# Attention over heads: the first sum as identity products on TensorE, products two tiles ahead, biases in wider products

### What does this kernel compute?

```python
q = x @ Wq + bq                                  # x: (4, 1024, 128), normed and modulated
kv = (x @ Wdown + bdown) @ Wup + bup             # latent of 32
q = q.reshape(B, T, 16, 8)
k, v = jnp.split(kv.reshape(B, T, 16, 16), 2, axis=-1)
# apply_rope turns q and k of a token by the same angle
att = jnp.einsum('bthd,btgd->bthg', q, k) / jnp.sqrt(8.)
att = jax.nn.softmax(att, axis=-1)
out = jnp.einsum('bthg,btgd->bthd', att, v)
return out.reshape(B, T, 128) @ Wout + bout      # then x = x + ga * this
```

### What was edited?

The first sum leaves VectorE: for each of the 8 elements of a head TensorE multiplies the identity by the 256 products of that element and accumulates the eight in PSUM. The products are therefore laid out with the element outermost, and k is stored like v. GpSimd's share goes from 13 and 13 heads to 11 and 10; VectorE has the rest. The first product is begun two tiles ahead, with three or four buffers where there were two or three. The bias of q is a row of the product with the latent, which now is 384 columns wide; the bias of the output, times the gate, is added by ScalarE, which also applies the gate, and VectorE adds the outcome to x. The latent and the output share a PSUM tile, the latent begins one tile earlier, and the weights are loaded during the norm, which is now called from this stage.

```diff
-    POOL1, POOL2 = 13, 13
+    POOL1, POOL2 = 11, 10
...
+        def weights(sp):
+            for dst, name in ((wq[:, :], "h1_wq"), (wqkv[:, :, :], "h1_wqkv"), (wdown[:, :], "h1_wdown"),
+                              (wo[:, :], "h1_wo")):
+                sp.dma_start(dst, ins[name]).then_inc(loaded, 16)
+            sp.wait_ge(loaded, 16 * 4)
+        adaln(c, 1, SA, CA, weights)
...
         def product1(eng, q, n, h0, h1):
-            k = qk[:, n % 3, 1, :].rearrange("p (g d) -> p g d", d=HD)
-            shape = [P, h1 - h0, HEADS, HD]
-            q = q[:, h0 * HD:h1 * HD].rearrange("p (h d) -> p h d", d=HD)
-            return eng.tensor_tensor(pr1[:, n % 2, h0:h1, :, :], q.unsqueeze(2).to_broadcast(shape),
-                                     k.unsqueeze(1).to_broadcast(shape), ALU.mult)
+            shape = [P, HD, h1 - h0, HEADS]
+            q = q[:, h0 * HD:h1 * HD].rearrange("p (h d) -> p d h", d=HD)
+            return eng.tensor_tensor(pr1[:, n % 3, :, h0:h1, :], q.unsqueeze(3).to_broadcast(shape),
+                                     kd[:, n % 4, :, :].unsqueeze(2).to_broadcast(shape), ALU.mult)
...
+                def scores(n):
+                    pe.wait_ge(pool1, n + 1)
+                    pe.wait_ge(share1, n + 1)
+                    if n >= 2:
+                        pe.wait_ge(e_ready, n - 1)
+                    for d in range(HD):
+                        mm = nc.tensor.matmul(sc_ps[:, n % 2, 0:HEADS * HEADS], c.ident[:, :],
+                                              pr1[:, n % 3, d, :, :].rearrange("p h g -> p (h g)"), start=(d == 0),
+                                              stop=(d == HD - 1))
+                    mm.then_inc(red1, 1)
...
                 for n in range(KT + 1):
+                    if n + 1 < KT:
+                        scores(n + 1)
+                    if n + 3 < KT:
+                        project(n + 3)
                     if n:
                         turn_back(n - 1)
-                    if n % NQ == 1 and n // NQ + 1 < NT:
+                    if n % NQ == 0 and n // NQ + 1 < NT:
                         latent(n // NQ + 1)
-                    if n + 2 < KT:
-                        project(n + 2)
                     if n and n % NQ == 0:
                         out(n // NQ - 1)
...
+                def gated(u):
+                    act.wait_ge(o_mm, u + 1)
+                    nc.scalar.activation(lat_o_ps[:, :], lat_o_ps[:, :], ACT.Identity, bias=c0[:, u:u + 1],
+                                         scale=c.mod[:, 1, GA, u:u + 1]).then_inc(o_ready, 1)
...
-                def reduce1(n):
-                    dve.wait_ge(pool1, n + 1)
-                    dve.wait_ge(share1, n + 1)
-                    if n >= 2:
-                        dve.wait_ge(e_ready, n - 1)
-                    nc.vector.reduce_sum(scores_of(n), pr1[:, n % 2, :, :, :], AX.X).then_inc(red1, 1)
...
                 own1(0)
+                own1(1)
                 for n in range(KT + 1):
                     if n < KT:
-                        reduce1(n)
-                        if n + 1 < KT:
-                            own1(n + 1)
                         maximum(n)
                         shift(n)
...
                     if n < KT:
                         own2(n)
                         denominators(n)
+                    if n + 2 < KT:
+                        own1(n + 2)
```

More of the change, by code:

```diff
@@ L1289, in sem @@
             return s.enter_context(nc.semaphore(f"h1_{name}"))
-        wq, wkv = sb("wq", [P, P]), sb("wkv", [33, 2, P])
-        bq, bout, one = sb("bq", [1, P]), sb("bout", [1, P]), sb("one", [1, TILE])
-        wdown, wo = sb("wdown", [P, 32]), sb("wo", [P, P])
+        wq, wqkv, wdown, wo = sb("wq", [P, P]), sb("wqkv", [33, 3, P]), sb("wdown", [P, 32]), sb("wo", [P, P])
+        loaded, set_ = sem("loaded"), sem("set")
+        def weights(sp):
[3 more added lines that the diff above has]
+            sp.wait_ge(loaded, 16 * 4)
@@ L1294, in stage_head_attention @@
+        adaln(c, 1, SA, CA, weights)
         lat = sb("lat", [33, 2, TILE])
-        qk, vd = sb("qk", [P, 3, 2, P]), sb("vd", [P, 3, HD, HEADS])
-        pr1, pr2 = sb("pr1", [P, 2, HEADS, HEADS, HD]), sb("pr2", [P, 2, HEADS, HD, HEADS])
+        q, kd, vd = sb("q", [P, 4, P]), sb("kd", [P, 4, HD, HEADS]), sb("vd", [P, 4, HD, HEADS])
+        pr1, pr2 = sb("pr1", [P, 3, HD, HEADS, HEADS]), sb("pr2", [P, 2, HEADS, HD, HEADS])
         e = sb("e", [P, 2, HEADS, HEADS])
         mx, den, rden = sb("mx", [P, HEADS]), sb("den", [P, HEADS]), sb("rden", [P, 2, HEADS])
-        on, y = sb("on", [P, 2, P]), sb("y", [P, 2, TILE])
@@ L1300, in stage_head_attention @@
-        qkv_ps = psum("qkv_ps", [P, 2, 4, P])
-        lat_ps, y_ps, o_ps, sum_ps = (psum(n, [P, TILE]) for n in ("lat_ps", "y_ps", "o_ps", "sum_ps"))
+        on, y, c0 = sb("on", [P, 2, P]), sb("y", [P, 2, TILE]), sb("c0", [P, NT])
+        qkv_ps = psum("qkv_ps", [P, 3, 4, P])
+        lat_o_ps, y_ps, sum_ps = (psum(n, [P, TILE]) for n in ("lat_o_ps", "y_ps", "sum_ps"))
         sc_ps = psum("sc_ps", [P, 2, TILE])
-        (loaded, set_, lat_mm, lat_ready, qkv_mm, qkv_ready, pool1, share1, red1, max_done, s_ready, e_ready, pool2,
-         share2, den_done, rden_done, red2, on_ready, turned, y_ready, o_mm, x_ready) = (sem(n) for n in (
-             "loaded", "set", "lat_mm", "lat_ready", "qkv_mm", "qkv_ready", "pool1", "share1", "red1", "max_done",
+        (lat_mm, lat_ready, qkv_mm, qkv_ready, pool1, share1, red1, max_done, s_ready, e_ready, pool2,
+         share2, den_done, rden_done, red2, on_ready, turned, y_ready, o_mm, o_ready, x_ready) = (sem(n) for n in (
+             "lat_mm", "lat_ready", "qkv_mm", "qkv_ready", "pool1", "share1", "red1", "max_done",
@@ L1306, in stage_head_attention @@
              "s_ready", "e_ready", "pool2", "share2", "den_done", "rden_done", "red2", "on_ready", "turned", "y_ready",
-             "o_mm", "x_ready"))
+             "o_mm", "o_ready", "x_ready"))
         def scores_of(n):
@@ L1326, in stage_head_attention @@
         with nc.Block() as block:
[L1327 to L1331, removed]
             @block.tensor
@@ L1337, in latent @@
                         pe.wait_ge(lat_ready, u)
-                    nc.tensor.matmul(lat_ps[0:32, :], wdown[:, :], c.h_t[:, u * TILE:(u + 1) * TILE], start=True,
+                    if u >= 3:
+                        pe.wait_ge(x_ready, u - 2)
+                    nc.tensor.matmul(lat_o_ps[0:32, :], wdown[:, :], c.h_t[:, u * TILE:(u + 1) * TILE], start=True,
                                      stop=True).then_inc(lat_mm, 1)
@@ L1344, in project @@
                         pe.wait_ge(lat_ready, u + 1)
-                    if n >= 2:
-                        pe.wait_ge(share2, n - 1)
-                    ps, here = qkv_ps[:, n % 2, :, :], lat[:, u % 2, j * P:(j + 1) * P]
+                    if n >= 3:
+                        pe.wait_ge(share2, n - 2)
+                    ps, here = qkv_ps[:, n % 3, :, :], lat[:, u % 2, j * P:(j + 1) * P]
                     nc.tensor.matmul(ps[:, 0, :], c.h_t[:, n * P:(n + 1) * P], wq[:, :], start=True, stop=False,
                                      skip_group_check=True)
-                    nc.tensor.matmul(ps[:, 0, :], one[:, 0:P], bq[:, :], start=False, stop=True, skip_group_check=True)
-                    nc.tensor.matmul(ps[:, 1:3, :], here, wkv[:, :, :], start=False, stop=True,
+                    nc.tensor.matmul(ps[:, 0:3, :], here, wqkv[:, :, :], start=False, stop=True,
                                      skip_group_check=True).then_inc(qkv_mm, 1)
+                def scores(n):
[8 more added lines that the diff above has]
+                    mm.then_inc(red1, 1)
                 def turn_back(n):
@@ L1362, in out @@
                     pe.wait_ge(y_ready, u + 1)
+                    pe.wait_ge(lat_ready, min(u + 3, NT))
                     if u:
                         pe.wait_ge(x_ready, u)
-                    nc.tensor.matmul(o_ps[:, :], wo[:, :], y[:, u % 2, :], start=True, stop=False)
-                    nc.tensor.matmul(o_ps[:, :], bout[:, :], one[:, :], start=False, stop=True).then_inc(o_mm, 1)
-                pe.wait_ge(loaded, 16 * 6)
+                    nc.tensor.matmul(lat_o_ps[:, :], wo[:, :], y[:, u % 2, :], start=True, stop=True).then_inc(o_mm, 1)
                 pe.wait_ge(set_, 2)
@@ L1372, in _ @@
                 project(1)
+                project(2)
+                scores(0)
                 for n in range(KT + 1):
+                    if n + 1 < KT:
+                        scores(n + 1)
+                    if n + 3 < KT:
+                        project(n + 3)
                     if n:
                         turn_back(n - 1)
-                    if n % NQ == 1 and n // NQ + 1 < NT:
+                    if n % NQ == 0 and n // NQ + 1 < NT:
                         latent(n // NQ + 1)
-                    if n + 2 < KT:
-                        project(n + 2)
```

(63 more changed lines are left out.)

### What does the profiler show before the change?

The page is one execution under the profiler, slowest core; times in us unless marked ns, Lnnn a source line. Parts: engine busy times, 40 slices in busy tenths (PEclk is TensorE's granted clock), DMA queues, the critical chain, the costliest instruction groups (busy, mean ns, idle before and its releaser), DMA issues. The chain is left out here.

```text
span 2524.0 us, 31564 instructions
## 1 busy us (share of the span) xinstructions
PE 1892.3 (75%) x11422; PEld 1137.2 (45%) x11489; DVE 1448.0 (57%) x2089; ACT 875.1 (35%) x1571; POOL 1071.7 (42%) x684
## 2 busy tenths in 40 slices
PE   5888888765999455558881498879715799878799
PEld 3333333222359222227661266679702466537554
DVE  0589898996641688876452365623225466635134
ACT  2655556432321311133230333535404245354221
POOL 0768686860000588851656333154275112011320
PEclk9899999998985555566895699679957799876799
DMA  4434333431000000002242100212221566413011
GB/s 166 140 127 143 126 142 127 148 119 68 1 1 1 3 0 0 1 0 84 73 84 57 31 1 1 100 44 66 48 53 45 126 156 164 112 34 133 25 60 59
DMA packets 100376, 181.14 MB, mean 72 GB/s; under 512 B 18105, under 2 KB 66117, under 8 KB 96030
## 3 DMA queue, kind: packets, MB, share of 16 engines
q1 hardware_dynamic: 89921, 158.09, 19.8%
q0 software_dynamic: 10304, 21.04, 3.7%
HBM read 139.87 MB, written 38.90 MB: 71 GB/s over the span
## 5 line engine op out<-in xcount | busy, mean ns | idle before, releaser
L2991 POOL TENSOR_TENSOR ma_dbu<-ma_dtu,ma_bsb 128x1024 f32<-128x1024 f32 x128 | 300.9, 2357 | 116.6 <-DVE ma_state L3029 116.5
L3029 DVE TENSOR_TENSOR_SCAN ma_state<-ma_da_ps,ma_dbu 128x1024 f32<-128x1024 f32 x128 | 292.2, 2283 | 65.6 <-ACT ma_da_ps L2838 65.2
L2706 PE MATMUL ma_y_ps<-ma_hc,ident 128*128 128x512 f32 x512 | 246.8, 604 | 1.1 <-DVE ma_hc L3038 1.1
L1317 POOL TENSOR_TENSOR h_pr<-h_qk 128x1664 f32<-128x1664 f32 x32 | 117.5, 3673 | 305.2 <-ACT h_vd L1398 305.2
L2838 ACT ACTIVATE ma_da_ps<-ma_dt,ma_a 128x512 f32<-128x512 f32 x256 | 169.4, 685 | 164.8 <-DVE ma_state L3029 164.5
L554 POOL DMA_INDIRECT m_got<-slots_back,m_index x128 | 121.5, 949 | 107.2 <-ACTq L549 68.8
L3038 DVE TENSOR_TENSOR ma_hc<-ma_state,ma_c_ps 128x1024 f32<-128x1024 f32 x128 | 156.2, 1220 | 16.1 <-PE ma_c_ps L2691 10.7
L2448 DVE TENSOR_REDUCE L3a_neg<-L3a_mx_ps 128x4 f32<-128x512 f32 x128 | 88.0, 688 | 100.5 <-PE L3a_mx_ps L2279 100.3
L591 PE MATMUL m_c_tr_ps<-ident,m_both 128*128 128x128 f32 x64 | 17.8, 435 | 159.7 <-DVE m_both L578 159.7
L2706 PEld LDWEIGHTS ma_y_ps<-ma_hc,ident 128*128 128x128 f32 x512 | 98.7, 193 | 84.9 <-issue 64.5
L2691 PE MATMUL ma_c_ps<-ma_bc,ma_pick 96*128 96x512 bf16 x256 | 78.7, 389 | 73.2 <-DVE ma_hc L3038 73.1
(11 more groups left out here) (408 smaller groups left out, 4494.2 us busy)
## 6 DMA issues: line engine op xcount, KB each, us to landing
ma_bsb<-ma_b_rows SPq DMA_DIRECT2D x128, 512.0 KB, 3.6
m_w<-in_m_w SPq DMA_DIRECT2D x6, 2048.0 KB, 12.5
slots_back<-m_out SPq DMA_DIRECT2D x38, 256.0 KB, 2.4
L3a_q<-L_q_parts SPq DMA_DIRECT2D x48, 192.0 KB
L3a_k<-L_k_parts SPq DMA_DIRECT2D x48, 192.0 KB
L_out<-L3a_o_sb SPq DMA_DIRECT2D x32, 256.0 KB, 3.5
slots_sent<-r_rows SPq DMA_DIRECT2D x24, 256.0 KB, 2.5
spread<-zeros SPq DMA_DIRECT2D x4, 1024.0 KB, 10.1
```

The lines of the kernel that those rows point to most:

```text
L1317: return eng.tensor_tensor(pr1[:, n % 2, h0:h1, :, :], q.unsqueeze(2).to_broadcast(shape), k.unsqueeze(1).to_broadcast(shape), ALU.mult)
L2706: mm = nc.tensor.matmul(y_ps[:, t, :], c.ident[:, :], hc[:, n % 2, part_of(t)], start=False, stop=(j % NS == NS - 1))
L2991: tt(dbu[:, n % 3, :], dtu[:, h, :], bsb[:, n % 4, :], ALU.mult).then_inc(S["dbu_ready"], 1)
L3029: nc.vector.tensor_tensor_scan(state[:, n % 2, :], da_of(n).rearrange("p t n -> p (t n)"), dbu[:, n % 3, :], 0.0, ALU.mult, ALU.add).then_ ...
```

### What were the times without the change?

| | |
|---|---|
| median of 3 runs | 2523.16 us (2510.88 to 2523.5) |
| profiled execution | 2525.91 us, span 2524.0 us |
| mean granted TensorE clock | 0.819 of full speed |
| busy over the span | PE 75%, DVE 57%, ACT 35%, POOL 42% |
| this stage | first product begins at 844.0 us, last addition to x at 1115.4 us |

### What was predicted before the run?

GpSimd and VectorE, nearly full and working in turn, bound the stage at 8.3 us per tile; 6.2 saves 67 us, plus most of 7.3 at the start, less some 9: net 65, so 2458 us, range 2438 to 2488.

### What happened to the run time?

The edit saved 2.7% of the run time.

The kernel takes 2452.43 us (2442.7 to 2457.93, four runs) against 2519.5 us before: a ratio of 0.9734, interval 0.9692 to 0.9776, or 67 us less. The profiled execution after took 2442.7 us, span 2440.9 us, mean granted clock 0.872.

What follows compares the result with a forecast made beforehand.

Steps and rivals of the forecast that it cites:

- The clock: TensorE in this stage: saturated products should raise its granted clock from 0.50, as a busy stretch elsewhere was granted 1.00.
- The rival: TensorE's clock stays at 0.50: about 11 us per tile, 86 us more, about 2605 us; slower was given 0.05.
- 6.2 us per tile: Stage pace after the change, from about 8.3 us, with GpSimd, VectorE and TensorE overlapping at about 6 us each.
- VectorE's five heads more: VectorE's products: 640 elements gained, at most 0.93 us per tile, against 2.25 us lost with the first sum.
- The wait for the latent every fourth tile goes: Stage loop: with products two tiles ahead, the wait in every fourth tile was to vanish; no separate size given.
- Removes most of the 7.3 us: Stage start: loading the weights behind the norm was to remove most of TensorE's 7.3 us wait.
- 2.1 x 32 = 67 us: Whole stage: 2.1 us saved per tile over 32 tiles, 67 us.
- The corrections outside it: Beside the pace: most of 7.3 us saved at the start, some 9 us given back for fill, gating and late clock.

### Why the prediction came out right, and where its steps missed

**The main cause.** From the first to the last maximum, a stretch of 31 tiles, the stage went from 251.9 to 191.1 us. With the order, the buffers and the wider bias products of the change, but the first sum (over the 8 elements of a head) on VectorE in its old layout and the old split, it took 226.1 us: 25.8 us come from these. How much of that is the look-ahead is not shown; in the changed kernel, one tile of look-ahead in place of two cost 15.0 us. With the sum on TensorE too, but the old split, 207.4 us: 18.7 us more. With GpSimd's heads cut to 11 and 10, 191.1 us: 16.3 us. So the larger part, 35 of 61 us, hangs on the sum leaving VectorE. It took GpSimd as well: ahead of the 18.7 us both engines were full (VectorE busy 127.52 and GpSimd 130.00 of 130 us), and behind them GpSimd still was, with VectorE at 95.36. The pace could fall because the sum on TensorE allows a layout in which GpSimd's first product takes 3.17 in place of 3.70 us, and then because the freed VectorE took heads from GpSimd.

**The clock: as forecast.** The forecast rested on TensorE rising from half clock under the new products. It was granted 0.50 in a busy stretch of 10 us near the stage's start, and 0.97 in mid-stage; with the sum put back on VectorE it stayed at 0.50. The rival, a clock that stays at 0.50 with 11 us per tile on TensorE, did not come about (its 86 us on 2523 would make 2609 us, not 2605). The eight products of a tile took 3.62 us at full clock where 3.8 was estimated.

**6.2 us per tile: right as a total (6.16), with luck.** The loads of the engines were taken as about 6 us each, and 0.2 us added. GpSimd's were scaled by heads to 3.11 + 2.83 = 5.94; they are 2.71 + 2.88 = 5.60, since the first product costs 1.93 ns per element in the new layout and 2.21 in the old. VectorE's five heads more, 640 elements, were put at 0.93 us at most; they cost 0.61: its two products take 0.767 and 0.944 us now, and took 0.557 and 0.543 before. The row of the second one before:

```profile
L1323 DVE TENSOR_TENSOR h_pr<-h_e,h_qkv_ps 128x384 f32<-128x384 f32 x32 | 17.4, 543 | 0.4 <-ACT h_e L1407 0.4
```

Against these smaller loads stands a wait that the forecast did not have: with the output product of a finished group moved behind the next tile's sum, the stretch took 178.6 us, 5.76 per tile, which is near GpSimd's 5.60. The two misses, some 0.3 us of load and 0.4 us of wait, nearly cancel.

The Trainium skill, "GPSIMD Engine Reference", section "Elementwise — side-by-side cycle accounting", has about 2.6 cycles per element for an operation of two tensors (there an addition), at the 1.2 GHz of its section "Specifications"; by that 1664 elements are an estimated 3605 ns. The old layout agrees within 3% (3673 to 3701 ns); the new one, at 3170 ns, is below it, and the measurement decides.

**"The wait for the latent every fourth tile goes": missed.** Where the sum stays on VectorE and the rest of the change is kept, every fourth interval is still longer, 7.73 against 7.13 us, where it was 10.05 against 7.7; an earlier latent alone, in the kernel before, moved the long interval to another tile and left the time as it was (ratio 0.9988, 0.9963 to 1.0013). In the changed kernel a wait of the same period stood up elsewhere: TensorE takes latent and output product ahead of the next tile's sum, the output product waits 1.24 us for ScalarE's copy, and VectorE then waits for the sum, 1.52 us in three of seven groups and 3.21 us in two, 13.3 us in all. The first interval of a group is 7.25 to 8.95 us in all but the last, the others mostly 5.5 to 6.1. Moving the output product behind the sum brought it to 5.65 to 5.69 us and the stretch down by 12.5 us; the whole kernel, 2447.9 us, is not told apart from 2452.43.

**"Removes most of the 7.3 us" at the start: missed.** From the load of ScalarE's table to the first product on GpSimd took 9.8 us before (834.28 to 844.05) and 7.3 after (830.59 to 837.92): 2.4 us. The weights no longer end TensorE's wait, but it still waits 5.1 us, now until VectorE has set up the stage's constants. In both kernels 3.6 us of this wait pass ahead of the table's load, while VectorE ends the norm, so the weights could give back no more than the other 3.7 us.

**The total.** 2.1 x 32 = 67 us was forecast from the pace, and 61 us came in 31 intervals. The corrections outside it, 7 us less at the start and 9 us more for fill, gating and clock, were to be 2 us more together and came out as 1 us less (62.0 us for the whole stage), with 2.4 of the 7 us at the start. The predicted 65 us and the measured 67 agree within the interval, 56 to 78 us of 2519.5; the stage itself shows 62, and the rest is not shown to come from the change.

### What carries over to other kernels?

When two engines are both nearly full, taking work off one helps only as far as the other gets shorter too: with the sum moved and the old split kept, VectorE was idle for 35 of 130 us behind a full GpSimd, and the redrawn split brought another 16.3 us. Look also at what a move does to the layout of the data on the other engines; here GpSimd's shorter product, 0.53 us in each of 31 intervals, was as large as the redrawn split. An engine that newly lies on the path brings its in-order waits with it: place products that wait for another engine behind the ones that others wait for (12.5 us here).

### What did the runs show of the hardware?

The same product of 1664 elements on GpSimd took 3.70 us with the head's element innermost, and 3.17 us with it outermost, with VectorE busy 95.36 of 130 us beside it (3.170 us) and with it nearly full, 127.93 of 130 (3.171 us). The other way round, VectorE's sum of 2048 values took 2.28 us over the innermost axis and 3.65 us over the outermost, whose steps are 1024 bytes. The Trainium skill, "SBUF — State Buffer", section "Door 1: The DMA port swizzle", says that accesses which cross to a new line of 16 bytes pay a penalty; the 3.65 us agree with it in direction, and no run here varies the step further.

TensorE's clock fell behind some short waits and not behind others of the same length. In the kernel after, the output product waits 1.23 to 1.24 us for ScalarE's copy in six groups. Behind two of these waits the granted clock fell from 1.00 to 0.50; behind the other four it stayed at 1.00. First a group where it fell, in windows (stretch, length, busy us of PE, PEld, DVE, ACT and POOL, granted clock, DMA), then the output product and the sum of a group where it stayed (start, length):

```profile
920.00:926.00 6.00, 5.33 (x20) 2.96 (x18) 5.81 (x9) 0.95 (x5) 6.00 (x3) 1.00 0.00 0
926.00:930.00 4.00, 2.97 (x5) 1.68 (x6) 3.93 (x6) 1.26 (x3) 4.00 (x2) 0.65 0.01 4
```

```profile
902.24 1.12 PE L1377 MATMUL h_lat_o_ps<-h_y,h_wo 128*128 128x512 f32 x2 [1.24 <-ACT h_y L1428]
903.20 3.62 PE L1360 MATMUL h_sc_ps<-h_pr,ident 128*128 128x256 f32 x16
```

The 0.65 is a mean over a window that holds both levels. Where the clock fell, the output product took 1.92 us in place of 1.12 and the sum behind it 4.55 in place of 3.62: 1.73 us beside the wait of 1.24 us. That is about the difference between the intervals of the two groups, 8.95 us, and the 7.25 us of three of the others. What decides whether the clock falls behind such a wait is not shown.
